# Graph attention on one core: whole-array TensorE products, and 5 instead of 7 tiles of 32 gathered by TensorE

## The chip, the cores and the metric

The kernel runs on one core of one Trainium2 chip. The metric is the device time of one execution in microseconds (us); a profiled execution gives the rows that are shown here. The engines are TensorE (PE in the rows, its weight loads PEld), VectorE (DVE), ScalarE (ACT), GpSimd (POOL) and SyncE (SP, its DMA queue SPq).

## The reference, cut to what matters

```python
n, F, H, D = 6250, 64, 4, 16              # nodes, features, heads; 206250 edges, sorted by dst
Qh, Kh, Vh = x @ Wq.T + bq, x @ Wk.T + bk, x @ Wv.T + bv
Ee = edge_attr @ We.T + be
score = (Kh[src] * Qh[dst] * (1.0 / np.sqrt(D)) * Ee).sum(-1)      # per head
score = jnp.exp(jnp.clip(score, -5.0, 5.0))
msg = Vh[src] * score[..., None]
wV = jax.ops.segment_sum(msg, dst, num_segments=n)
return _layernorm(x + wV)
```

All data is float32. Each edge needs the k and v rows of its source node (at random places of a table) and the q row of its destination (edges are sorted by destination, so these lie close together).

## The kernel before, in words

The 206250 edges are cut into 1612 tiles of 128 edges, and these into 202 groups of 8 tiles; the last group has 4. The program has three parts.

**The head.** TensorE computes k, v and q for all nodes in 7 chunks; k and v go to a table in HBM (`kv_table`, 128 float32 values a node) and q to another (`q_table`, three bfloat16 parts a node whose sum is the float32 value). ScalarE and VectorE split q into these parts chunk by chunk (`second_part`, `third_part`, L477 and L572). SP stores the chunks (`store_q`, L352) and at L369 waits until all 7 have landed, before it loads the windows of q for the first groups. GpSimd issues the first 17 gathers already here (`EARLY`). A barrier of all engines ends the head.

**The main part** works through the groups in a fixed order, with every engine's program written out by hand as a loop over four groups (slots 0 to 3; TensorE's and VectorE's loop over eight). For each group `g`:

- The k and v rows of the sources come in two ways. Most of the 8 tiles are gathered from `kv_table` by an indirect DMA that GpSimd issues, one instruction for each tile of 128 rows (`gather`, L290; the instruction is L293). The last `PE_OF[slot]` tiles of the group (2, 2, 2, 1 in the four slots) are not gathered from HBM: VectorE makes one-hot matrices of the source numbers (L882), TensorE picks blocks of x rows with them (`gather_x`, 14 products of 448 columns, L744 and L745), VectorE selects the row in the block (L894, L900), TensorE turns the rows (L754) and multiplies them by the k and v weights (`project`, L762 and L764), and ScalarE copies the result into `kv`. In all 346 tiles go this way and 1266 through GpSimd.
- TensorE computes the edge term (`multiply_edges`, L700 and L704) and fetches q rows out of the 64-node window of the group with a one-hot matrix (`fetch_q`, L719). These products use 64 of the array's 128 rows each, two halves beside each other; `fetch_q` has one product for each of the three parts of q.
- VectorE multiplies k, q and the edge term (L931, L937), sums per head (L942), clips (L946), and after ScalarE's exponential (L844) multiplies v by the score (`msg`, L953).
- TensorE sums the messages per destination (`sum_messages`, L733; 64 of the array's columns for each product, even and odd tiles in two halves), and VectorE adds the sums into `acc`.

GpSimd's gathers for group `g` wait for the indices and for `msg` of group `g - 4`, which frees the slot. VectorE's first product for a group (L931) waits for the group's gathers to land:

```python
pool.wait_ge(msg_made, g - SLOTS + 1)
...
dve.wait_ge(kv_gathered[slot], 16 * gathered(slot, i))
```

**The tail** turns `acc`, normalises each node's row and stores the output.

Of the kernel before, what the change touches and what calls it, by code (L numbers as in the profile page):

```python
# [5 lines left out]
F32 = mybir.dt.float32  # L6
# [6 lines left out]
ds = bass.ds  # L13
# [34 lines left out]
PE_OF = (2, 2, 2, 1)  # L48
PE_BEFORE = (0, 2, 4, 6)
# [10 lines left out]
def gnn_kernel(nc, xT, x_nodes, x_blocks, w_kvq, We_t, be_row, src_tab, src_rows, src_cols, dst_tab,  # L60
               dst_rows, dst_first, attr, out):
    ctx = ExitStack()
    with ctx:
# [6 lines left out]
        def sem(name):  # L70
# [4 lines left out]
        q_table = nc.dram_tensor("q_table", [NPAD, 3 * F], BF16, kind="Internal").ap()  # L75
# [11 lines left out]
        w_half = sb("w_half", [P, 2 * F], F32)  # L87
# [9 lines left out]
        be_sb = sb("be_sb", [P, PAIRS, F], BF16)  # L97
        b_kv = sb("b_kv", [P, 2 * F], BF16)
        we_sb = sb("we_sb", [P, F], F32)
# [5 lines left out]
        q_win = sb("q_win", [P, SLOTS, 3, F], BF16)  # L105
# [6 lines left out]
        q_rest = sb("q_rest", [P, 2, CH, F], F32, first)  # L112
# [4 lines left out]
        part_row = sb("part_row", [P, 3], F32, first)  # L117
# [21 lines left out]
        edge_ps = [ps(f"edge_ps{i}", [P, 2, 2, PAIRS, F], F32) for i in range(2)]  # L139
# [4 lines left out]
        spent_q = [edge_ps[i][:, 0, 1, :, :].rearrange("p k f -> p (k f)") for i in range(2)]  # L144
# [4 lines left out]
        edge_banks = [edge_ps[i][:, half, :, :, :].rearrange("p a k f -> p a (k f)")  # L149
                      for half in range(2) for i in range(2)]  # L150
# [6 lines left out]
        def edge_pairs(slot, what, n):  # L157

            return edge_ps[slot % 2][:, :, what, 0:n // 2, :]

        def by_half(a):

            return a.rearrange("p (k h) f -> p h k f", h=2)

        def q_stage(c):

            part = kv_stage[:, c * CH:(c + 1) * CH, :].rearrange("p t f -> p (t f)").bitcast(BF16)
            return part[:, 0:CH * 3 * F].rearrange("p (t s f) -> p t s f", s=3, f=F)
# [35 lines left out]
        q_part0 = sem("q_part0")  # L204
        q_rested = sem("q_rested")
        q_part1 = sem("q_part1")
# [33 lines left out]
        ee_made = sem("ee_made")  # L240
# [22 lines left out]
        assert len(pass_sems) == 6 * SLOTS + 27  # L263
# [62 lines left out]
        with nc.Block() as block:  # L326
            @block.sync
            def _(sp):
# [11 lines left out]
                q_rows = q_table.rearrange("(p t) (s f) -> p t s f", t=NT, s=3)  # L340
# [7 lines left out]
                sp.dma_start(we_sb[0:F, :], We_t).then_inc(we_loaded, 16)  # L348
                sp.dma_start(we_sb[F:2 * F, :], We_t).then_inc(we_loaded, 16)
                sp.dma_start(w_half[0:F, :], w_kvq[0:F, 0:2 * F]).then_inc(we_loaded, 16)  # L350
                sp.dma_start(w_half[F:2 * F, :], w_kvq[0:F, 0:2 * F]).then_inc(we_loaded, 16)
                def store_q(c):  # L352
                    sp.wait_ge(q_staged, c + 1)
                    sp.dma_start(q_rows[:, c * CH:(c + 1) * CH, :, :], q_stage(c)).then_inc(q_stored, 16)
# [27 lines left out]
            def _(pool):  # L382
                pool.memset(ones[:, :], 1.0).then_inc(ones_made, 1)
                pool.wait_ge(ones_made, 1)
                for c in range(DVE_ONES, CHUNKS):
# [24 lines left out]
                pool.tensor_tensor(part_row[:, :], ident[:, 0:3], ident[:, F:F + 3], ALU.add).then_inc(be_step, 1)  # L410
                pool.wait_ge(be_step, 5)
                pool.tensor_scalar(be_rows[:, 0, :], be_parts[:, 0, :], part_row[:, 0:1], None, ALU.mult).then_inc(be_step, 1)
                pool.tensor_scalar(be_rows[:, 1, :], be_parts[:, 1, :], part_row[:, 1:2], None, ALU.mult).then_inc(be_step, 1)
                pool.wait_ge(be_step, 7)
                pool.tensor_tensor(be_rows[:, 0, :], be_rows[:, 0, :], be_rows[:, 1, :], ALU.add).then_inc(be_step, 1)
                pool.wait_ge(be_step, 8)
                pool.tensor_scalar(be_rows[:, 1, :], be_parts[:, 2, :], part_row[:, 2:3], None, ALU.mult).then_inc(be_step, 1)
                pool.wait_ge(be_step, 9)
                pool.tensor_tensor(be_sb[:, :, :], be_rows[:, 0:1, 0:F].to_broadcast([P, PAIRS, F]),
                                   be_rows[:, 1:2, 0:F].to_broadcast([P, PAIRS, F]), ALU.add).then_inc(be_step, 1)  # L420
                pool.tensor_tensor(b_kv[:, :], be_rows[:, 0, F:3 * F], be_rows[:, 1, F:3 * F], ALU.add).then_inc(be_step, 1)
                pool.wait_ge(be_step, 11)
# [8 lines left out]
            def _(pe):  # L431
# [24 lines left out]
                for c in range(CHUNKS):  # L456
                    if c >= len(q_banks):
                        pe.wait_ge(q_rested, c - 2)
# [11 lines left out]
            def _(act):  # L470
# [24 lines left out]
            def _(dve):  # L495
                dve.memset(zero[:, :], 0.0).then_inc(zero_set, 1)
                dve.memset(eps[:, :], EPS).then_inc(zero_set, 1)
                for c in range(DVE_ONES):
# [4 lines left out]
                                  ALU.mult).then_inc(wq_scaled, 1)  # L503
                base_b = base_f[:, :].unsqueeze(2).to_broadcast([P, G, T])
# [67 lines left out]
                def third_part(c):  # L572
                    dve.wait_ge(q_part1, c + 1)
                    dve.tensor_tensor(q_stage(c)[:, :, 2, :], q_rest[:, c % 2, :, :],
                                      q_stage(c)[:, :, 1, :], ALU.subtract).then_inc(q_staged, 1)

# [3 lines left out]
                for c in range(CHUNKS):  # L580
                    dve.wait_ge(q_part0, c + 1)
                    if c >= 2:
                        dve.wait_ge(q_staged, c - 1)
                    dve.tensor_tensor(q_rest[:, c % 2, :, :],
                                      bank(q_banks[c % 3], CH * F).rearrange("p (t f) -> p t f", f=F),
                                      q_stage(c)[:, :, 0, :], ALU.subtract).then_inc(q_rested, 1)
                    if c >= 1:
                        third_part(c - 1)
# [7 lines left out]
                    elif c == 5:  # L596
                        find_bases()
                third_part(CHUNKS - 1)

                dve.scalar_tensor_tensor(out=dst_neg[:, :, :], in0=base_b, scalar=minus_general[:, :],  # L600
                                         in1=dst_neg[:, :, :], op0=ALU.mult, op1=ALU.add).then_inc(dst_step, 1)
                for parity in range(2):
                    dve.tensor_scalar(node_of[parity], node_of_i[:, :], ROUND, None, ALU.add).then_inc(constants_made, 1)
# [20 lines left out]
        onehot_t = sb("onehot_t", [P, 2, PAIRS * P], BF16, middle)  # L624
# [7 lines left out]
        with nc.Fori(0, passes) as this_pass:  # L632
            with nc.Block() as block:
                @block.sync
                def _(sp):
                    def load_next(g, i, slot):
# [8 lines left out]
                        sp.wait_ge(ee_made, 2 * (g - SLOTS + 1))  # L645
# [506 lines left out]
```

## Time and profile before

| | us |
|---|---|
| median of 3 runs | 1644.2 |
| range of the runs | 1643.62 to 5152.95 |
| profiled execution, time | 1644.29 |
| profiled execution, span of its instructions | 1642.5 |
| TensorE busy / VectorE busy / GpSimd busy | 1567.5 / 1429.7 / 1217.1 |

The span is what the rows below lie in; 1.8 us of the profiled execution's time lie around it. The busy times count an engine's instructions from start to end; for TensorE the end is modelled, and a product's end overlaps the start of the next one. The rows that the prediction uses are in a section of their own below.

### The profile page before, as it was taken

To read this page: it belongs to the slowest core of one execution; us is meant where nothing else is said; L and a number is where in the kernel's file an instruction comes from. 1 tells how busy PE (TensorE), PEld (TensorE's weight loads), DVE (VectorE), ACT (ScalarE), POOL (GpSimd) and SP (SyncE) were. 2 spreads that over 40 slices of the span, in tenths; PEclk is the share of its full clock that TensorE was granted. 3 is DMA by queue.
4 is the path that set the end of the run, shared out by engine and by line. 5 is a ranking of instruction groups with operands and counts; after the bars stand their busy time and mean duration, and the time that the engine had idled before them with its cause. 6 is when DMAs were issued, how large, how long until landed. Compare 5 with 4: busy or idle time off the path is not lost. (4 is left out here: it accounts for less than half of the span.)

```text
span 1642.5 us, 58065 instructions
## 1 busy us (share of the span) xinstructions
PE 1567.5 (95%) x18046; PEld 1406.9 (86%) x18046; DVE 1429.7 (87%) x2542; ACT 931.0 (57%) x2857; POOL 1217.1 (74%) x1298
## 2 busy tenths in 40 slices
PE   6599999999999999999999999999999999999993
PEld 6598898898888888888888888888888888888883
DVE  6598998998998898888988888889888989888985
ACT  3555655655655655655655555555555565565562
POOL 6677777777777777777777777777777777777774
PEclk8799999999999999999999999999999999999995
DMA  9755555555555555555555655555555555555541
GB/s 298 172 147 143 141 147 140 146 142 141 143 143 141 137 139 149 139 136 149 140 139 137 147 140 138 140 145 141 141 137 145 143 138 138 150 140 136 144 119 61
DMA packets 197529, 236.36 MB, mean 144 GB/s; under 512 B 95864, under 2 KB 122592, under 8 KB 197312
## 3 DMA queue, kind: packets, MB, share of 16 engines
q1 hardware_dynamic: 156992, 152.99, 32.8%
q0 software_dynamic: 40512, 83.05, 22.2%
q8 instruction: 14, 0.23, 0.1%
q14 instruction: 11, 0.09, 0.0%
HBM read 228.46 MB, written 7.40 MB: 144 GB/s over the span
## 5 line engine op out<-in xcount | busy, mean ns | idle before, releaser
L293 POOL DMA_INDIRECT kv<-kv_table,idx x1266 | 1199.4, 947 | 394.4 <-issue 384.3
L744 PE MATMUL xg_bank<-x_hi,src_onehot 128*128 128x448 f32 x2422 | 903.0, 373 | 7.2 <-DVE src_onehot L882 0.8
L745 PE MATMUL xg_bank<-x_lo,src_onehot 128*128 128x448 f32 x2422 | 882.3, 364 | 0.0
L744 PEld LDWEIGHTS xg_bank<-x_hi,src_onehot 128*128 128x128 f32 x2422 | 454.3, 188 | 54.1 <-issue 11.9
L745 PEld LDWEIGHTS xg_bank<-x_lo,src_onehot 128*128 128x128 f32 x2422 | 454.9, 188 | 32.8
L821 ACT ACTIVATE distance<-iota_w,dst_neg 128x64 f32<-128x64 f32 x1612 | 429.1, 341 | 0.0
L882 DVE TENSOR_TENSOR src_onehot<-r_row,xg_bank 128x896 fp32r<-128x896 f32 x346 | 372.7, 1077 | 0.0
L894 DVE SCALAR_TENSOR_TENSOR x_sel<-iota_v,src_block,xg_bank 128x448 f32<-128x448 f32 x346 | 234.3, 677 | 63.7 <-PE xg_bank L745 56.5
L847 ACT COPY xg_t_sb<-turn_sum 128x128 f32<-128x128 f32 x198 | 52.5, 265 | 367.0 <-PE turn_sum L754 353.2
L900 DVE TENSOR_REDUCE xg_sb<-x_sel 128x64 f32<-128x448 f32 x346 | 214.5, 620 | 11.9
L704 PE MATMUL edge_ps<-we_sb,attr_sb 64*128 64x64 f32 x3224 | 215.0, 269 | 0.0
L931 DVE TENSOR_TENSOR kq<-kv,edge_ps 128x512 f32<-128x512 f32 x202 | 138.2, 684 | 85.9 <-DMA kv<-kv_table,idx 73.9
L704 PEld LDWEIGHTS edge_ps<-we_sb,attr_sb 64*128 64x128 f32 x3224 | 203.2, 189 | 1.7
L844 ACT ACTIVATE edge_ps<-edge_ps 128x32 f32<-128x32 f32 x202 | 36.7, 182 | 256.2 <-DVE edge_ps L946 244.7
L733 PEld LDWEIGHTS turn_sum<-onehot,msg 128*64 128x64 f32 x3224 | 111.8, 139 | 61.3 <-issue 54.9
L733 PE MATMUL turn_sum<-onehot,msg 128*64 128x64 f32 x3224 | 139.8, 230 | 15.5 <-DVE acc L919 15.5
L807 ACT ACTIVATE dst_square<-dst_row,minus_row 128x512 f32<-128x512 int32 x202 | 143.6, 711 | 16.0 <-PEq L326 16.0
L812 ACT ACTIVATE onehot_t<-dst_square 128x512 bf16<-128x512 f32 x202 | 127.3, 630 | 23.1
L953 DVE TENSOR_TENSOR msg<-kv,edge_ps 128x512 f32<-128x512 f32 x202 | 136.9, 678 | 3.6 <-ACT edge_ps L844 3.6
L942 DVE TENSOR_REDUCE edge_ps<-kqe 128x32 f32<-128x512 f32 x202 | 137.6, 681 | 0.1
L937 DVE TENSOR_TENSOR kqe<-kq,edge_ps 128x512 f32<-128x512 f32 x202 | 135.7, 672 | 0.1
L832 ACT ACTIVATE onehot<-distance 128x512 f32<-128x512 f32 x202 | 127.6, 632 | 10.4
(113 smaller groups left out, 961.1 us busy)
## 6 DMA issues: line engine op xcount, KB each, us to landing
attr_sb<-attr SPq DMA_DIRECT2D x201, 256.0 KB
dst_row<-dst_rows SPq DMA_DIRECT2D x402, 128.0 KB
kv<-kv_table,idx POOLq DMA_INDIRECT x1266
r_row<-r_table SPq DMA_DIRECT2D x148, 128.0 KB
q_win<-q_table SPq DMA_DIRECT2D x404, 24.0 KB
idx<-src_tab SPq DMA_DIRECT2D x206, 4.0 KB, 4.1
r_row<-r_table SPq DMA_DIRECT2D x50, 64.0 KB
kv_table<-kv_stage SPq DMA_DIRECT2D x7, 448.0 KB, 6.2
```

The source lines that it names most:

```text
L293: pool.indirect_dma_start(out=kv[:, slot, t, :], out_offset=None, in_=kv_table, in_offset=bass.IndirectOffsetOnAxis(ap=idx[:, slot, t:t + ...
L704: mm = pe.matmul(edge_ps[slot % 2][:, half, 0, k, :], attr_sb[halves[half], slot, k * P:(k + 1) * P], we_sb[halves[half], :], start=False, ...
L733: mm = pe.matmul(sum_ps[half, slot % 2, 0:W], msg[:, slot % 2, t, :], onehot[:, slot, t, :], start=(t < 2), stop=(t >= n - 2))
L744: pe.matmul(xg, src_onehot[:, parity, u, :], x_hi[:, u, :], start=(u == 0), stop=False)
L745: mm = pe.matmul(xg, src_onehot[:, parity, u, :], x_lo[:, u, :], start=False, stop=(u == U - 1))
L807: act.activation(dst_square[:, 0:n], dst_row[:, slot, 0:n], ACT.Square, bias=minus_row[:, ds(g, 1)]).then_inc(dst_squared, 1)
L821: made = act.activation(distance[:, t, :], iota_w[:, :], ACT.Square, bias=dst_neg[:, ds(g, 1), t:t + 1].rearrange("p o t -> p (o t)"))
L882: dve.tensor_tensor(src_onehot[:, parity, :, :], r_row[:, slot, k:k + 1, :].to_broadcast([P, U, P]), node_of[parity].unsqueeze(2).to_broad ...
L894: dve.scalar_tensor_tensor(out=x_sel[:, :, :].rearrange("p f v -> p (f v)"), in0=iota_v[:, :], scalar=src_block[:, ds(q, 1)], in1=bank(xg_ ...
L900: dve.tensor_reduce(xg_sb[:, j % 2, k, :], x_sel[:, :, :], AX_X, ALU.add).then_inc(x_summed, 1)
L931: dve.tensor_tensor(by_half(kq[:, 0:n, :]), by_half(kv[:, slot, 0:n, 0:F]), edge_pairs(slot, 1, n), ALU.mult).then_inc(kq_made, 1)
L942: dve.tensor_reduce(score[slot % 2][:, 0:n * H], kqe[:, 0:n, :].rearrange("p t (h d) -> p (t h) d", d=D), AX_X, ALU.add).then_inc(score_su ...
```

## The change

`PE_OF` goes from (2, 2, 2, 1) to (2, 1, 1, 1): of every 32 tiles (four groups) TensorE gathers 5 instead of 7, and GpSimd 27 instead of 25. q is kept as one float32 value instead of three bfloat16 parts, so the splitting steps in the head go. The products that used half of the array's rows or columns take the whole array: two tiles lie on top of each other in the 128 rows, and the weights beside them are block-diagonal with zeros (`we_pair`, `w_pair`, and `q_win` with zeroed halves); `sum_messages` multiplies two tiles' messages by two tiles' one-hot matrices and uses two of the four blocks that come out.

```diff
-PE_OF = (2, 2, 2, 1)
-PE_BEFORE = (0, 2, 4, 6)
+PE_OF = (2, 1, 1, 1)
+PE_BEFORE = (0, 2, 3, 4)
...
-        q_table = nc.dram_tensor("q_table", [NPAD, 3 * F], BF16, kind="Internal").ap()
+        q_table = nc.dram_tensor("q_table", [NPAD, F], F32, kind="Internal").ap()
...
-            rows = q_table[ds(base, W), :].rearrange("n (s f) -> n s f", s=3)
-            sp.dma_start(q_win[0:W, slot, :, :], rows).then_inc(q_loaded[slot], 16)
-            sp.dma_start(q_win[W:2 * W, slot, :, :], rows).then_inc(q_loaded[slot], 16)
+            for half in range(2):
+                sp.dma_start(q_win[half * W:(half + 1) * W, slot, half, :], q_table[ds(base, W), :])\
+                  .then_inc(q_loaded[slot], 16)
...
+                sp.wait_ge(pairs_zeroed, 3)
...
-                def second_part(c):
-                    act.wait_ge(q_rested, c + 1)
-                    act.copy(q_stage(c)[:, :, 1, :], q_rest[:, c % 2, :, :]).then_inc(q_part1, 1)
-
...
-                    act.copy(q_stage(c)[:, :, 0, :], bank(q_banks[c % 3], CH * F)
-                             .rearrange("p (t f) -> p t f", f=F)).then_inc(q_part0, 1)
-                    if c >= 1:
-                        second_part(c - 1)
-                second_part(CHUNKS - 1)
+                    act.copy(q_stage(c), bank(q_banks[c % 3], CH * F).rearrange("p (t f) -> p t f", f=F))\
+                       .then_inc(q_staged, 1)
...
+                dve.memset(we_pair[:, :, :], 0.0).then_inc(pairs_zeroed, 1)
+                dve.memset(w_pair[:, :, :], 0.0).then_inc(pairs_zeroed, 1)
+                dve.memset(q_win[:, :, :, :], 0.0).then_inc(pairs_zeroed, 1)
...
-                        for half in range(2):
-                            pe.matmul(edge_ps[slot % 2][:, half, 0, 0:n, :], ones[halves[half], :],
-                                      be_sb[halves[half], 0:n, :], start=True, stop=False)
+                        ee = edge_rows(slot, 0, 2 * n).rearrange("p t f -> p (t f)")
+                        pe.matmul(ee, ones[:, :], be_sb[:, 0:2 * n, :].rearrange("p t f -> p (t f)"), start=True, stop=False)
                         for k in range(n):
-                            for half in range(2):
-                                mm = pe.matmul(edge_ps[slot % 2][:, half, 0, k, :],
-                                               attr_sb[halves[half], slot, k * P:(k + 1) * P],
-                                               we_sb[halves[half], :], start=False, stop=(k == n - 1))
-                                if k == n - 1:
-                                    mm.then_inc(ee_made, 1)
+                            pe.matmul(ee[:, k * P:(k + 1) * P], attr_sb[:, slot, k * P:(k + 1) * P],
+                                      we_pair[:, :, :].rearrange("p h f -> p (h f)"), start=False, stop=(k == n - 1))
...
-                            for s in range(3):
-                                for half in range(2):
-                                    rows = slice(half * W, (half + 1) * W)
-                                    mm = pe.matmul(edge_ps[slot % 2][:, half, 1, k, :],
-                                                   onehot_t[rows, slot % 2, k * P:(k + 1) * P], q_win[rows, slot, s, :],
-                                                   start=(s == 0), stop=(s == 2))
-                                    if k == n - 1 and s == 2:
-                                        mm.then_inc(qe_made, 1)
+                            mm = pe.matmul(qe[:, k * P:(k + 1) * P], onehot_t[:, slot % 2, k * P:(k + 1) * P],
+                                           q_win[:, slot, :, :].rearrange("p h f -> p (h f)"), start=True, stop=True)
+                        mm.then_inc(qe_made, 1)
...
-                        for t in range(n):
-                            half = slice(t % 2 * F, (t % 2 + 1) * F)
-                            mm = pe.matmul(sum_ps[half, slot % 2, 0:W], msg[:, slot % 2, t, :],
-                                           onehot[:, slot, t, :], start=(t < 2), stop=(t >= n - 2))
+                        for t in range(0, n, 2):
+                            mm = pe.matmul(sum_ps[:, slot % 2, :], msg[:, slot % 2, t:t + 2, :].rearrange("p t f -> p (t f)"),
+                                           onehot[:, slot, t:t + 2, :].rearrange("p t w -> p (t w)"),
+                                           start=(t == 0), stop=(t == n - 2))
...
-                        for n, half in enumerate(halves):
-                            pe.matmul(turn_sum[:, n, 3, :], ones[half, :], b_kv[half, :], start=True, stop=False)
-                        for n, half in enumerate(halves):
-                            pe.matmul(turn_sum[:, n, 3, :], xg_t_sb[half, :], w_half[half, :], start=False, stop=True)\
-                              .then_inc(kv_projected, 1)
+                        pe.matmul(rows, ones[:, :], b_kv[:, 0:k, :].rearrange("p k n -> p (k n)"), start=True, stop=False)
+                        pe.matmul(rows, xg_t_sb[:, :], w_pair[:, 0:k, :].rearrange("p k n -> p (k n)"), start=False, stop=True)\
+                          .then_inc(kv_projected, 1)
```

GpSimd's loop over four groups, before; each row of DMAs is one group's gathers, `x6` meaning six instructions one behind the other:

```order
39 L293 DMA kv<-kv_table,idx 128x128 x6
40 L674 REGISTER_ALU
41 L293 DMA kv<-kv_table,idx 128x128 x6
42 L674 REGISTER_ALU
43 L293 DMA kv<-kv_table,idx 128x128 x6
44 L674 REGISTER_ALU
45 L293 DMA kv<-kv_table,idx 128x128 x7
```

These are 25 gathers in four groups. The same loop in the changed kernel:

```order
38 L283 DMA kv<-kv_table,idx 128x128 x6
39 L647 REGISTER_ALU
40 L283 DMA kv<-kv_table,idx 128x128 x7
41 L647 REGISTER_ALU
42 L283 DMA kv<-kv_table,idx 128x128 x7
43 L647 REGISTER_ALU
44 L283 DMA kv<-kv_table,idx 128x128 x7
```

Two of the four groups have one gather more, 27 in all; nothing else has come between the gathers.

TensorE's products of one step between two runs of `gather_x`, before, in a step for a group with two tiles gathered by TensorE: turn of the rows, sum of the messages, projection (two rows), edge term (two rows), q; a row's `x8` counts products:

```order
61 L754 MATMUL turn_sum<-ident,xg_sb 128x128
62 L733 MATMUL turn_sum<-onehot,msg 64x64 x8
63 L762 MATMUL turn_sum<-b_kv,ones 128x128 x2
64 L764 MATMUL turn_sum<-w_half,xg_t_sb 128x128 x2
65 L700 MATMUL edge_ps<-be_sb,ones 128x256 x2
66 L704 MATMUL edge_ps<-we_sb,attr_sb 128x64 x8
67 L719 MATMUL edge_ps<-q_win,onehot_t 128x64 x24
```

Behind the turn these are 46 products on half the array. The same place in the changed kernel, in a step with one tile gathered by TensorE:

```order
47 L717 MATMUL turn_sum<-ident,xg_sb 128x128
48 L695 MATMUL turn_sum<-onehot,msg 128x128 x4
49 L725 MATMUL turn_sum<-b_kv,ones 128x128
50 L726 MATMUL turn_sum<-w_pair,xg_t_sb 128x128
51 L672 MATMUL edge_ps<-be_sb,ones 128x512
52 L674 MATMUL edge_ps<-we_pair,attr_sb 128x128 x4
53 L684 MATMUL edge_ps<-q_win,onehot_t 128x128 x4
```

The order of the work has stayed; behind the turn there are now 15 wider products on the whole array.

## Rows read from the trace of the kernel before

**Rows 1.** The page: busy time, share of the span and instructions of each engine.

```profile
PE 1567.5 (95%) x18046; PEld 1406.9 (86%) x18046; DVE 1429.7 (87%) x2542; ACT 931.0 (57%) x2857; POOL 1217.1 (74%) x1298
```

**Rows 2.** Waits: engine, line, released by: us in total, times, longest.

```profile
POOL kv L293 <- issue: 384.3, 1236, 7.9
...
DVE kq L931 <- DMA kv<-kv_table,idx: 73.9, 64, 6.6
...
POOL kv L293 <- DVE msg L953: 8.6, 28, 0.3
```

**Rows 3.** Line L293: duration min/median/max in ns, first and last start.

```profile
L293 POOL DMA_INDIRECT kv<-kv_table,idx x1266: 938/944/3187, 24.1 to 1615.7; - x181
```

**Rows 4.** Timeline of GpSimd: first and last gather of the main part.

```profile
57.54 0.94 POOL L293 DMA_INDIRECT kv<-kv_table,idx  x1 [7.91 <-issue]
...
1615.70 0.95 POOL L293 DMA_INDIRECT kv<-kv_table,idx  x1 [0.30 <-issue]
```

**Rows 5.** Timeline of GpSimd: gathers near the end of the head.

```profile
44.94 0.94 POOL L293 DMA_INDIRECT kv<-kv_table,idx  x1 [0.30 <-issue]
...
47.43 0.95 POOL L293 DMA_INDIRECT kv<-kv_table,idx  x1 [0.30 <-issue]
```

**Rows 6.** Busy times there: PE, PEld, DVE, ACT, POOL, granted clock, DMA share, GB/s.

```profile
43.90:49.60 5.70, 0.00 (x0) 0.00 (x0) 0.00 (x0) 0.00 (x0) 4.48 (x5) 0.50 0.37 88
```

**Rows 7.** Timeline of TensorE: one step and the two gathered tiles behind it.

```profile
804.82 0.27 PE L754 MATMUL turn_sum<-ident,xg_sb 128*128 128x128 f32 x1
...
807.37 0.47 PE L744 MATMUL xg_bank<-x_hi,src_onehot 128*128 128x448 f32 x1
...
813.14 0.27 PE L754 MATMUL turn_sum<-ident,xg_sb 128*128 128x128 f32 x1
```

**Rows 8.** Busy times while TensorE computes k and v, columns as in Rows 6.

```profile
8.00:12.00 4.00, 4.00 (x38) 4.00 (x38) 1.25 (x3) 1.57 (x3) 0.00 (x0) 1.00 1.04 248
```

**Rows 9.** Groups by line: VectorE's work for tiles gathered by TensorE.

```profile
L882 DVE TENSOR_TENSOR src_onehot<-r_row,xg_bank 128x896 fp32r<-128x896 f32 x346 | 372.7, 1077 | 0.0
L894 DVE SCALAR_TENSOR_TENSOR x_sel<-iota_v,src_block,xg_bank 128x448 f32<-128x448 f32 x346 | 234.3, 677 | 63.7 <-PE xg_bank L745 56.5
...
L900 DVE TENSOR_REDUCE xg_sb<-x_sel 128x64 f32<-128x448 f32 x346 | 214.5, 620 | 11.9
```

**Rows 10.** Waits of SP's queue.

```profile
SPq L369 <- DMA q_table<-kv_stage: 7.2, 1, 7.2
...
SPq L354 <- DVE kv_stage L574: 4.3, 5, 1.6
```

**Rows 11.** Timeline of SP: last stores of q, first load of a window.

```profile
31.90 1.98 SPq L354 DMA_DIRECT2D q_table<-kv_stage  x3
...
44.15 0.51 SPq L314 DMA_DIRECT2D q_win<-q_table  x1
```

**Rows 12.** DMA issues: count and size of the stores of q.

```profile
q_table<-kv_stage SPq DMA_DIRECT2D x7, 336.0 KB
```

**Rows 13.** Busy times by stretch, head, columns as in Rows 6.

```profile
20.00:24.00 4.00, 4.00 (x38) 4.00 (x37) 3.96 (x7) 2.83 (x6) 2.60 (x5) 1.00 0.88 318
24.00:28.00 4.00, 2.69 (x23) 2.58 (x22) 3.96 (x12) 1.20 (x3) 3.13 (x3) 0.92 0.79 250
28.00:32.00 4.00, 3.04 (x15) 2.85 (x14) 3.09 (x12) 1.92 (x4) 3.27 (x3) 0.50 1.00 325
...
40.00:44.00 4.00, 0.00 (x0) 0.00 (x0) 3.42 (x1) 0.36 (x1) 3.50 (x2) 0.50 0.83 286
```

**Rows 14.** Busy times by stretch, main part and its end, columns as in Rows 6.

```profile
100.00:1590.00 1490.00, 1473.77 (x17038) 1320.29 (x17037) 1333.50 (x2351) 866.16 (x2687) 1126.38 (x1194) 1.00 0.55 142
```

**Rows 15.** The same view, the last groups.

```profile
1596.00:1600.00 4.00, 1.82 (x37) 1.52 (x33) 3.12 (x7) 3.30 (x11) 3.09 (x4) 1.00 0.23 60
1600.00:1604.00 4.00, 1.00 (x35) 0.88 (x33) 0.76 (x3) 2.65 (x9) 3.08 (x4) 1.00 0.20 53
1604.00:1608.00 4.00, 2.95 (x38) 2.87 (x40) 2.36 (x6) 1.56 (x6) 3.00 (x4) 0.54 0.19 54
```

More of the change, by code:

```diff
@@ L136, in gnn_kernel @@
         cols_block = sb("cols_block", [P, 2, Q], F32, first)
-        edge_ps = [ps(f"edge_ps{i}", [P, 2, 2, PAIRS, F], F32) for i in range(2)]
+        edge_ps = [ps(f"edge_ps{i}", [P, 2, T, F], F32) for i in range(2)]
         xg_banks = [ps(f"xg_bank{i}", [P, 4, P], F32) for i in range(2)]
@@ L143, in gnn_kernel @@
         turn_bank, sum_ps = turn_sum[:, 0, :, :], turn_sum[:, 1, :, :]
-        spent_q = [edge_ps[i][:, 0, 1, :, :].rearrange("p k f -> p (k f)") for i in range(2)]
+        spent_q = [edge_ps[i][:, 1, :, :].rearrange("p t f -> p (t f)") for i in range(2)]
         p_ps = [b[:, 0:T * H] for b in spent_q]
@@ L148, in gnn_kernel @@
         node_of = [b[:, 3, F * V - 3 * P:F * V - 3 * P + U] for b in xg_banks]
-        edge_banks = [edge_ps[i][:, half, :, :, :].rearrange("p a k f -> p a (k f)")
-                      for half in range(2) for i in range(2)]
+        edge_banks = [edge_ps[i][:, what, :, :] for what in range(2) for i in range(2)]
         kv_banks = edge_banks
@@ L155, in bank, with edge_rows @@
             return b[:, :, :].rearrange("p a b -> p (a b)")[:, 0:n]
[L157 to L163, printed above, removed]
+        def edge_rows(slot, what, n):
+            return edge_ps[slot % 2][:, what, 0:n, :]
         def q_stage(c):
-            part = kv_stage[:, c * CH:(c + 1) * CH, :].rearrange("p t f -> p (t f)").bitcast(BF16)
-            return part[:, 0:CH * 3 * F].rearrange("p (t s f) -> p t s f", s=3, f=F)
+            part = kv_stage[:, c * CH:(c + 1) * CH, :].rearrange("p t f -> p (t f)")
+            return part[:, 0:CH * F].rearrange("p (t f) -> p t f", f=F)
         def kv_part(c, half):
@@ L347, in _ @@
                 sp.dma_start(src_cols_i[:, :], src_cols).then_inc(src_loaded, 16)
[L348 to L351, printed above, removed]
+                sp.wait_ge(pairs_zeroed, 3)
+                for half in range(2):
+                    rows = slice(half * F, (half + 1) * F)
+                    sp.dma_start(we_pair[rows, half, :], We_t).then_inc(we_loaded, 16)
+                    sp.dma_start(w_pair[rows, half, :], w_kvq[0:F, 0:2 * F]).then_inc(we_loaded, 16)
                 def store_q(c):
                     sp.wait_ge(q_staged, c + 1)
-                    sp.dma_start(q_rows[:, c * CH:(c + 1) * CH, :, :], q_stage(c)).then_inc(q_stored, 16)
+                    sp.dma_start(q_rows[:, c * CH:(c + 1) * CH, :], q_stage(c)).then_inc(q_stored, 16)
                 store_q(0)
@@ L457, in _ @@
                     if c >= len(q_banks):
-                        pe.wait_ge(q_rested, c - 2)
+                        pe.wait_ge(q_staged, c - 2)
                     for k in range(CH):
@@ L759, in project @@
                         pe.wait_ge(x_turned_kept, g - (PE_FROM - 1))
[L760 to L765 removed]
+                        k = pe_tiles(g, j % SLOTS)
+                        rows = turn_bank[:, 2:2 + k, :].rearrange("p k n -> p (k n)")
+                        pe.matmul(rows, ones[:, :], b_kv[:, 0:k, :].rearrange("p k n -> p (k n)"), start=True, stop=False)
+                        pe.matmul(rows, xg_t_sb[:, :], w_pair[:, 0:k, :].rearrange("p k n -> p (k n)"), start=False, stop=True)\
+                          .then_inc(kv_projected, 1)
                     def step(g, i, j, odd):
```

80 lines of the change are left out of this document (30 added, 50 removed).

## The prediction

> **What bounds the kernel now.** The page comes first, and it misleads: TensorE is busy for 95% of the span, VectorE for 87%, GpSimd for 74% [rows 1], so TensorE looks like the bound. The busy time of GpSimd leaves out what lies between its instructions, so I went on to the waits. There GpSimd's gathers wait 384.3 us in 1236 pieces for "issue", which means for nothing that the profile shows; for VectorE's messages, the one thing that could hold a gather back in the main part, they wait 8.6 us in 28 pieces of 0.3 [rows 2]. A gap of 0.30 us stands ahead of a gather whoever is named as its releaser, and the gather takes 0.944 us in the median [rows 3]. So the reader should see GpSimd as a chain without holes: the first gather of the main part starts at 57.54 and the last at 1615.70 [rows 4]. Of the 1266 gathers 17 are the head's, so 1249 lie in the main part, and 1558.16 us / 1248 steps = 1.2485 us a gather. That is the sum of 0.944 and 0.30 with nothing over: over 1558 us GpSimd never stops. On the other side VectorE waits for gathers to land, 73.9 us in 64 pieces [rows 2].
>
> The other engines come close, but not up to it. Four groups take GpSimd 25 x 1.2485 = 31.2 us. TensorE needs 5.77 us for two gathered tiles (807.37 to 813.14), 2.89 each, and 2.55 us for the rest of a step (804.82 to 807.37) [rows 7]: 7 x 2.89 + 4 x 2.55 = 30.4 us. It shows as busy nearly all the time [rows 14] because the modelled ends of its products cover small waits. The bound of the main part is GpSimd's issue of gathers, with TensorE 0.8 us in four groups behind it.
>
> **The change part by part.** *Gathers.* TensorE gathers 5 x 50 - 3 = 247 tiles instead of 346 (the 3 are those of the first two groups, which it doesn't serve); the 99 others become gathers of GpSimd, 1365 in all. All 99 lie in the main part, since the head still issues 17. Each costs 1.2485 us on the chain that sets the end: 99 x 1.2485 = **+123.6 us**. Is the price of a gather its own, or made by what runs beside it? In the head, from 43.9 to 49.6 us, VectorE, TensorE and ScalarE are all idle [rows 6], and two steps there take 47.43 - 44.94 = 2.49 us, 1.245 each [rows 5]. With everything else asleep a gather costs the same, so taking work off the others will not make it cheaper; and DMA is at 0.55 of its time in the main part [rows 14], so there is room for the rows. Only the head, with the DMA engines at 0.79 to 1.05, has gathers of up to 3.187 us [rows 3].
>
> *TensorE.* It loses 99 tiles of 2.89 us. What it gets instead is the whole-array form, which the trace of before has only in the head: products of 128 x 128 by 128 columns in float32, 38 instructions in 4.00 us at a granted clock of 1.00, 0.105 us each [rows 8], and two instructions to a product. Sums, edge term and q are 4 products each: 3 x 8 x 0.105 = 2.52 us. The bias of the edge term has 512 columns; 448 take 2.89 / 14 = 0.206, so 0.24. Projection and its bias are 2 x 0.105 + 0.06 = 0.27 for one tile, twice that for two, and the turn takes up to 0.27 [rows 7]. A step costs 3.30 us with one tile and 3.57 with two, against 2.55: the whole array is dearer here, above all for q. Four groups: 5 x 2.89 + 3 x 3.30 + 3.57 = 27.9 us, against 27 x 1.2485 = 33.7 for GpSimd. TensorE's distance to the bound grows from 0.8 to 5.8 us, so none of this reaches the end. I bound it both ways: if the products cost what the old ones did, TensorE needs 24.7 us; to take over it would need 33.7, and step costs of 4.8 instead of 3.4.
>
> *VectorE.* Three instructions a tile go, 1.077 + 0.677 + 0.620 = 2.37 us [rows 9], 235 us in 99 tiles. It waited for gathers before and will wait longer; worth nothing at the end. ScalarE's copies shrink too, at 57% busy [rows 1].
>
> *The head.* Splitting q into parts goes, and with it SP's waits of 4.3 us for the third part; the stores of q shrink from 336 KB to 224 KB a chunk. What sets the end of the head is SP: it waits 7.2 us at L369 for the stores to land [rows 10], which were issued until 33.88, and loads the first window at 44.15 [rows 11]; then come the windows, and the barrier. The DMA engines are at 0.83 to 1.00 from 28 to 44 us, moving 286 to 325 GB/s [rows 13]. 7 x 112 KB = 784 KB less [rows 12] is 2.5 to 2.8 us of that. Before it, from 20 to 28 us, 0.12 and 0.21 of the time was free, 1.3 us that earlier stores can use. I take **-3.0 us**, near the bytes' price; the ends are 0 (the other loads of the head land as late as now) and -7.2 (the whole wait goes).
>
> Three things are added there. VectorE zeroes three tensors of up to 512 columns; by the nearest rows, 0.62 to 1.08 us for 448 to 896 columns [rows 9], at most 3 us, and it is busy for 1.25 of 4.00 us at that place [rows 8], so the copies of k and v are late by under a microsecond if at all. GpSimd writes a larger bias, one such instruction's time more. Both could only delay the head's 17 gathers, and GpSimd is idle for 7.91 us behind these [rows 4]. SP's new wait for the zeros has the stores of q queued behind it, and the zeros are long there. All this: 0. The windows of q are two DMAs as before.
>
> *The tail.* From the end of the last gather, 1616.65, to the end of the span, 25.85 us, everything waits for that gather: unchanged, 0.
>
> The sum, on the profiled execution of 1644.3 us (0.1 above the median of the runs): 1644.3 + 123.6 - 3.0 = **1764.9 us**, 7.3% slower.
>
> **The rivals.** *TensorE's clock falls.* TensorE will wait some 5.8 us in every four groups; before, it hardly waited and kept a granted clock of 1.00, its 2.4 GHz, over the 1490 us of the main part [rows 14]. At the end of that part it was busy for 1.82 and then 1.00 of 4 us, still at 1.00, and only then fell to 0.50, which is 1.2 GHz [rows 15]; in the head it fell after a stretch in which it was busy for 2.69 of 4 us with narrow products [rows 13]. Afterwards its busy share would be 27.9 / 33.7 = 0.83, lowest in a step with one tile, (2.89 + 3.30) / 8.74 = 0.71, in between those cases. What falls to the lower level doubles, so TensorE becomes the bound when over (33.7 - 27.9) / 27.9 = 0.21 of its work is done there; at 0.3 four groups take 36.3 us, 50 x 2.6 = 130 us more, 1895 us. Against it: a TensorE at the lower level stops waiting, and so earns the clock back. In a sentence of its own: the Trainium skill ("TensorE: Matmul & The Clock Gate", HAM oscillation) says that waits between bursts of products can bring the clock down again and again, which speaks against this change; by that rule the time would be this rival's, and the trace shows such a fall only where TensorE was idle far longer than a step would leave it (busy 1.00 of 4.00 us) [rows 15]. 0.07.
>
> *Gathers get cheaper, and the kernel is not slower.* The place is GpSimd's main stretch: if VectorE's work stretched the gathers, 235 us less of it would shorten them. It decides from (1558.2 + 3.0) / 1347 = 1.159 us a gather, where the time is that of before; at 27.9 / 27 = 1.03 TensorE takes over, and four groups take 3.3 us less than now, 1644 - 165 - 3 = 1476 us. For it speaks only that VectorE is so busy; against it the 1.245 us beside idle engines. 0.03.
>
> *The whole-array products are far dearer than in the head.* If each of their 24 to 28 instructions in a step took 0.06 us more, TensorE would reach 33.7; at double the price (four groups 27.9 + 13.4 = 41.3) the time would be 1765 + 50 x 7.6 = 2145. Against it stands the same product, with other weights each time, at 0.105 us in the head [rows 8]. 0.02.
>
> **How the numbers follow.** The forecast has 0.88. Its own range is 1758 to 1772: the head between 0 and -7, and 0.002 us on the mean of 1347 steps. Most of what is left lies above, so the range reaches to 1785, a little way into the clock's case, and to 1756 below. A measurement of this kernel tells about 2% from no change, 33 us; nothing of the forecast or of the two rivals above it lies under that. The cheaper gathers give the rest: faster 0.02, within 2% 0.02, slower 0.96.
>
> **What would show it.** In the changed kernel's profile: 1365 gathers at a median of 0.94 us with 0.30 us between them and no wait for `msg`; the first of the main part at about 54.5 us; the last one 1347 x 1.2485 = 1681.8 us later, at about 1736; TensorE busy for a smaller share than 95% with waits of 1 to 3 us in the steps with one tile, VectorE near 1195 us busy and waiting for gathers in most groups; a granted clock of 1.00 throughout. It is wrong if a gather's step moves away from 1.25 us, or if GpSimd is seen to wait for VectorE, with TensorE at the lower clock or at dearer products behind it.

## The result, and the profile after

The changed kernel takes 1767.46 us (median of 8 runs, 1766.6 to 1768.37) against 1644.09 us beside it: a ratio of 1.075, with an interval of 1.0737 to 1.0762. It is 7.5% slower; the prediction was 1764.9. (One run of the kernel before, at 5152.95 us, was disturbed and stays out of the comparison.) The profiled execution took 1768.72 us, its span 1766.9.

The page of the changed kernel, its line of busy times, which answers to [rows 1]:

```profile
PE 1498.0 (85%) x9465; PEld 1348.0 (76%) x9566; DVE 1206.8 (68%) x2234; ACT 913.6 (52%) x2850; POOL 1312.9 (74%) x1396
```

Three of the engines are less busy in a longer span. Only GpSimd is busy for longer in us, and its share is the same 74%; read alone, the page names no bound. The waits of the changed kernel (us in total, times, longest), against [rows 2]:

```profile
DVE kq L893 <- DMA kv<-kv_table,idx: 435.9, 175, 6.6
POOL kv L283 <- issue: 421.1, 1362, 6.3
PEld turn_sum L695 <- DVE acc L881: 136.9, 92, 2.0
```

The gathers' line in the changed kernel (duration min/median/max in ns), against [rows 3]:

```profile
L283 POOL DMA_INDIRECT kv<-kv_table,idx x1365: 940/945/4070, 24.1 to 1739.4; - x195
```

VectorE's wait for gathers to land has gone from 73.9 to 435.9 us. TensorE, which hardly waited, now waits on VectorE's `acc`, which VectorE runs behind the product that waits for the gathers (L893). In 1362 of 1365 cases GpSimd's gathers wait for nothing but issue. The chain is the same as before, with 99 more links. Its ends in the timeline of GpSimd, the last gather of the head, the first and the last of the main part, against [rows 4, 5]:

```profile
49.13 0.94 POOL L283 DMA_INDIRECT kv<-kv_table,idx  x1 [0.30 <-issue]
56.41 0.94 POOL L283 DMA_INDIRECT kv<-kv_table,idx  x1 [6.33 <-issue]
...
1739.41 0.95 POOL L283 DMA_INDIRECT kv<-kv_table,idx  x1 [0.30 <-issue]
```

From 56.41 to 1739.41 lie 1347 steps of 1.2494 us. Now TensorE, in the timeline of one step of the changed kernel (start, duration, and in brackets the wait ahead), against [rows 7]:

```profile
800.50 1.16 PE L695 MATMUL turn_sum<-onehot,msg 128*128 128x128 f32 x8 [1.15 <-DVE acc L881]
801.74 0.23 PE L725 MATMUL turn_sum<-b_kv,ones 128*128 128x128 bf16 x1
801.80 0.44 PE L726 MATMUL turn_sum<-w_pair,xg_t_sb 128*128 128x128 f32 x2
802.30 1.05 PE L674 MATMUL edge_ps<-we_pair,attr_sb 128*128 128x128 f32 x8
803.19 1.06 PE L684 MATMUL edge_ps<-q_win,onehot_t 128*128 128x128 f32 x8
804.59 0.47 PE L707 MATMUL xg_bank<-x_hi,src_onehot 128*128 128x448 f32 x1 [0.34 <-DVE src_onehot L844]
```

Eight instructions of sums, edge term or q take 1.05 to 1.16 us, and TensorE waits 1.15 and 0.34 us within one step. Its clock over 1600 us of the main part, in a row with the columns of [rows 6], against [rows 14]:

```profile
100.00:1700.00 1600.00, 1394.22 (x8756) 1249.56 (x8851) 1114.38 (x2046) 843.84 (x2664) 1209.79 (x1281) 1.00 0.49 129
```

The granted clock is 1.00 in the mean, its 2.4 GHz. In the head, SP's waits, against [rows 10]:

```profile
SPq L312 <- DMA r_table<-rows_block: 1.4, 1, 1.4
...
SPq L360 <- DMA q_table<-kv_stage: 0.8, 1, 0.8
```

And SP's timeline there, against [rows 11]:

```profile
32.07 0.30 SPq L357 DMA_DIRECT2D r_table<-rows_block  x1
32.42 6.37 SPq L292 DMA_DIRECT2D attr_sb<-attr  x1
38.83 1.25 SPq L296 DMA_DIRECT2D dst_row<-dst_rows  x2
41.89 3.02 SPq L304 DMA_DIRECT2D q_win<-q_table  x4
46.35 0.34 SPq L312 DMA_DIRECT2D r_row<-r_table  x1
```

The wait for the stores of q fell from 7.2 to 0.8 us, but one issue behind them took 6.37 us, and the first window loads at 41.89 instead of 44.15: 2.26 us earlier. Then a wait of 1.4 us for `r_table` (made from the source numbers of the tiles that TensorE gathers) appears, which before had landed in time. The main part starts 1.13 us earlier (57.54 to 56.41). The next section shows that the long issue and the wait for `r_table` come with the new split and not with the smaller q.

### The profile page after: what moved, and what is told of

Same layout as the page of the kernel before. It is cut to its first block and busy times, and to the rows that moved or that the text cites. A ratio compares the mean times of both kernels' runs of the same rounds, so it can differ in the third digit from the quotient of the medians.

```text
span 1766.9 us, 39534 instructions
## 1 busy us (share of the span) xinstructions
PE 1498.0 (85%) x9465; PEld 1348.0 (76%) x9566; DVE 1206.8 (68%) x2234; ACT 913.6 (52%) x2850; POOL 1312.9 (74%) x1396
## 3 DMA queue, kind: packets, MB, share of 16 engines
q0 software_dynamic: 43680, 89.54, 20.5%
## 5 line engine op out<-in xcount | busy, mean ns | idle before, releaser
L707 PE MATMUL xg_bank<-x_hi,src_onehot 128*128 128x448 f32 x1729 | 653.1, 378 | 19.3 <-DVE src_onehot L844 18.1
L708 PE MATMUL xg_bank<-x_lo,src_onehot 128*128 128x448 f32 x1729 | 635.0, 367 | 0.0
L893 DVE TENSOR_TENSOR kq<-kv,edge_ps 128x512 f32<-128x512 f32 x202 | 138.5, 686 | 464.8 <-DMA kv<-kv_table,idx 435.9
L707 PEld LDWEIGHTS xg_bank<-x_hi,src_onehot 128*128 128x128 f32 x1729 | 324.9, 188 | 57.9 <-issue 24.3
L708 PEld LDWEIGHTS xg_bank<-x_lo,src_onehot 128*128 128x128 f32 x1729 | 325.1, 188 | 27.1
L695 PE MATMUL turn_sum<-onehot,msg 128*128 128x128 f32 x1612 | 227.1, 284 | 124.0 <-DVE acc L881 123.0
L695 PEld LDWEIGHTS turn_sum<-onehot,msg 128*128 128x128 f32 x1612 | 198.1, 193 | 159.1 <-DVE acc L881 136.9
L674 PE MATMUL edge_ps<-we_pair,attr_sb 128*128 128x128 f32 x1612 | 216.1, 278 | 34.8 <-ACT onehot_t L774 29.2
L674 PEld LDWEIGHTS edge_ps<-we_pair,attr_sb 128*128 128x128 f32 x1612 | 215.4, 194 | 13.1
L684 PE MATMUL edge_ps<-q_win,onehot_t 128*128 128x128 f32 x1612 | 214.9, 277 | 0.0
L684 PEld LDWEIGHTS edge_ps<-q_win,onehot_t 128*128 128x128 f32 x1612 | 198.5, 194 | 0.0
```

What stands on the lines that cost most here:

```text
L674: pe.matmul(ee[:, k * P:(k + 1) * P], attr_sb[:, slot, k * P:(k + 1) * P], we_pair[:, :, :].rearrange("p h f -> p (h f)"), start=False, st ...
L684: mm = pe.matmul(qe[:, k * P:(k + 1) * P], onehot_t[:, slot % 2, k * P:(k + 1) * P], q_win[:, slot, :, :].rearrange("p h f -> p (h f)"), s ...
L695: mm = pe.matmul(sum_ps[:, slot % 2, :], msg[:, slot % 2, t:t + 2, :].rearrange("p t f -> p (t f)"), onehot[:, slot, t:t + 2, :].rearrange ...
L707: pe.matmul(xg, src_onehot[:, parity, u, :], x_hi[:, u, :], start=(u == 0), stop=False)
L708: mm = pe.matmul(xg, src_onehot[:, parity, u, :], x_lo[:, u, :], start=False, stop=(u == U - 1))
L893: dve.tensor_tensor(kq[:, 0:n, :], kv[:, slot, 0:n, 0:F], edge_rows(slot, 1, n), ALU.mult).then_inc(kq_made, 1)
```

## The experiments

Theory: the end is set by max(GpSimd's gathers, TensorE's steps) in every four groups, and the change takes GpSimd from 25 to 27 gathers of 1.25 us. The rivals were TensorE's own costs and clock, and a price of a gather that depends on its surroundings.

**split_only: the kernel before with the new split alone.** Products, q in three parts and the head are the old ones.

```diff
-PE_OF = (2, 2, 2, 1)
-PE_BEFORE = (0, 2, 4, 6)
+PE_OF = (2, 1, 1, 1)
+PE_BEFORE = (0, 2, 3, 4)
```

> The kernel before with the split of the tiles alone changed (TensorE gathers 5 of 32 instead of 7); every product keeps its old form. If the number of GpSimd's gathers sets the time: 99 more at 1.2485 us, 1644 + 123.6 = 1768 us, with no change in the head. If the whole-array form of the products (or the float32 q) is what costs, the time stays at 1644 us or falls, since TensorE and VectorE lose work here.

Measured: 1768.69 us, ratio 1.0758 [1.0741, 1.0774]: the whole loss comes with these two lines. Its page (busy times, and the granted clock in 40 slices) shows something that was not expected:

```profile
PE 1439.2 (81%) x16363; PEld 1259.1 (71%) x16363; DVE 1213.8 (69%) x2245; ACT 908.7 (51%) x2857; POOL 1312.1 (74%) x1397
...
PEclk7798998989898989999888899898999999999985
```

Its waits have for GpSimd:

```profile
POOL kv L293 <- issue: 422.9, 1361, 8.4
```

And one stretch of 4 us, and most of the main part (columns as in [rows 6]):

```profile
300.00:304.00 4.00, 3.49 (x16) 2.99 (x12) 1.11 (x2) 1.79 (x3) 3.09 (x4) 0.50 0.34 86
...
100.00:1600.00 1500.00, 1257.51 (x14347) 1096.24 (x14341) 1046.37 (x1919) 784.70 (x2501) 1133.98 (x1202) 0.91 0.50 131
```

TensorE's clock falls to 0.50, 1.2 GHz, again and again; its mean over the main part is 0.91. So the clock rival's mechanism exists, in this kernel, but it costs nothing here: with the old products TensorE needed 24.7 of 33.7 us (the prediction's bound), and what the slow stretches add fits into the rest. GpSimd still waits for issue alone.

I had expected no change in the head, and there is one. Two lines of SP's timeline, a long issue and the first window, and the first gather of the main part:

```profile
35.45 5.44 SPq L302 DMA_DIRECT2D attr_sb<-attr  x1
44.59 0.51 SPq L314 DMA_DIRECT2D q_win<-q_table  x1
58.47 0.94 POOL L293 DMA_INDIRECT kv<-kv_table,idx  x1 [8.41 <-issue]
```

With q's stores as large as before, SP's wait for them falls to 1.4 us all the same, the issue ahead of it takes 5.44 us, and a wait of 0.8 us for `r_table` appears. The main part starts 0.93 us later than in the kernel before.

**whole_only: the changed kernel with the old split.** Here the whole-array products have to carry 7 tiles of 32.

```diff
-PE_OF = (2, 1, 1, 1)
-PE_BEFORE = (0, 2, 3, 4)
+PE_OF = (2, 2, 2, 1)
+PE_BEFORE = (0, 2, 4, 6)
```

> The changed kernel with the old split (7 of 32 tiles by TensorE, 1266 gathers); products on the whole array and q in one part stay. If GpSimd's gathers alone set the time whatever TensorE costs: 1643 us, the time before less a microsecond of the head. If TensorE takes over, as its price by my sum says (four groups 7 x 2.89 + 3 x 3.57 + 3.30 = 34.2 us against GpSimd's 31.2): 1643 + 50 x 3.0 = 1793 us, and GpSimd is seen to wait for the messages.

Measured: 1771.16 us, ratio 1.0769 [1.0753, 1.0786]. TensorE takes over, at 22 us less than my price for it. Its page:

```profile
PE 1721.1 (97%) x10952; PEld 1608.4 (91%) x10952; DVE 1425.1 (80%) x2531; ACT 946.0 (53%) x2850; POOL 1217.4 (69%) x1297
```

GpSimd's waits:

```profile
POOL kv L283 <- issue: 359.8, 1092, 5.5
POOL kv L283 <- DVE msg L914: 146.9, 162, 1.3
```

The timeline of TensorE, two turns and the first product of `gather_x` between them:

```profile
804.57 0.27 PE L717 MATMUL turn_sum<-ident,xg_sb 128*128 128x128 f32 x1
...
808.03 0.45 PE L707 MATMUL xg_bank<-x_hi,src_onehot 128*128 128x448 f32 x1
...
813.78 0.27 PE L717 MATMUL turn_sum<-ident,xg_sb 128*128 128x128 f32 x1
```

The wait for `msg`, 8.6 us in the kernel before [rows 2], is 146.9: the sign that GpSimd is held by the others. A step with two tiles takes 808.03 - 804.57 = 3.46 us, its tiles 5.75; a step with one tile, from 820.17 to 823.42 in the same timeline, 3.25. In the old form, with q in three parts, a step took 2.55 us [rows 7]: for this work the whole array is the dearer form. Four groups: 7 x 2.875 + 3 x 3.46 + 3.25 = 33.75 us against GpSimd's 31.2, so 50 x 2.55 = 127 us more. So either half alone costs 125 or 127 us, and both together 123: the time follows the engine that needs most after the change, and the costs of two engines do not add up.

The head, in the same three lines as for `split_only`:

```profile
31.50 0.54 SPq L292 DMA_DIRECT2D attr_sb<-attr  x1
39.12 3.03 SPq L304 DMA_DIRECT2D q_win<-q_table  x4
54.68 0.94 POOL L283 DMA_INDIRECT kv<-kv_table,idx  x1 [5.53 <-issue]
```

With the smaller q and the old split there is no long issue and no wait for `r_table`. The first window loads 5.03 us earlier than in the kernel before and the main part starts 2.86 us earlier.

**Gathers left out.** Each leaves out the fetch of one tile in every group from the 5th to the 200th (196 gathers), or of two (392), in the kernel before or the changed one; products and sums run on old data. The core of the edit is the count of fetched tiles:

```diff
+        def fetched(g, slot):
+            return pool_tiles(g, slot) - (0 if isinstance(g, int) and not SLOTS <= g < PE_END else 1)
...
-            for t in range(first, min(end, pool_tiles(g, slot))):
+            for t in range(first, min(end, fetched(g, slot))):
```

> The kernel before without the last gather of each of the groups 4 to 199 (196 gathers left out; those tiles use old k and v rows, so the output is not the reference's). If nothing but GpSimd's count mattered: 196 x 1.2485 = 245 us less, 1399 us. My sum has TensorE only 0.8 us in four groups behind GpSimd, so I expect TensorE to take over at 30.4 us in four groups: 1644 - 49 x 0.8 = 1605 us, 1595 to 1625, with GpSimd waiting for messages.

> The changed kernel without the last gather of each of the groups 4 to 199 (196 gathers left out; those tiles use old k and v rows). GpSimd then needs 23 x 1.2495 = 28.7 us in four groups. TensorE's steps, as measured with the old split and the whole-array form (3.46 us with two tiles, 3.25 with one, 2.875 a tile), need 3 x 3.25 + 3.46 + 5 x 2.875 = 27.6 us. If GpSimd still sets the time: 1767 - 49 x 5.0 = 1522 us, up to 1540 with the waits that two nearly equal engines make for each other. If VectorE's or ScalarE's waits or the clock of TensorE hold it: far over 1540.

> The changed kernel without the last two gathers of each of the groups 4 to 199 (392 left out; those tiles use old k and v rows). GpSimd needs 19 x 1.2495 = 23.7 us in four groups, TensorE 27.6. TensorE should take over: 1767 - 49 x (33.7 - 27.6) = 1468 us, 1465 to 1490, with GpSimd waiting for messages. If the count of gathers still set the time: 1767 - 392 x 1.2495 = 1278 us.

Measured, one run each: 1618.36, 1522.07 and 1487.62 us. GpSimd's waits in `before_skip1`:

```profile
POOL kv L297 <- issue: 270.6, 855, 6.5
POOL kv L297 <- DVE msg L957: 264.1, 188, 1.7
```

In `after_skip1`, where the wait for `msg` comes in pieces of at most 0.3 us, the gap that stands ahead of every gather:

```profile
POOL kv L287 <- issue: 343.4, 1107, 6.3
POOL kv L287 <- DVE msg L918: 17.4, 57, 0.3
```

In `after_skip2`:

```profile
POOL kv L287 <- DVE msg L918: 252.8, 187, 1.9
POOL kv L287 <- issue: 235.7, 742, 6.3
```

That it is TensorE that holds the messages back shows in VectorE's waits for its products, in `before_skip1` and in `after_skip2`:

```profile
DVE x_sel L898 <- PE xg_bank L749: 96.0, 147, 0.9
...
DVE kq L897 <- PE edge_ps L688: 120.2, 152, 3.8
```

TensorE is busy for 97% and 96% of the span there, VectorE for 88% and 81%. The same 196 gathers are worth 26 us before and 245 us after: 1.252 us each after, where TensorE stood far behind GpSimd, and little before, where it stood close behind. Since 49 times four groups were shortened, TensorE's need can be read: before 31.2 - 25.8 / 49 = 30.7 us (predicted 30.4), after 33.7 - 279.8 / 49 = 28.0 (27.9 in the prediction; 27.6 by the steps of `whole_only`, and `after_skip2` is 20 us over the 1468 that follow from these).

**What a gather is paid for.** In the changed kernel each gather fetches half: 64 of 128 values of 128 rows (`half_bytes`, the place of v holds ones), or whole rows for 64 of 128 edges (`half_rows`, the rest is one). In `half_bytes` the edit cuts the table into twice as many rows and leaves the indices as they are, so the 64 values are not the k of the edge's source, as expected below, but half a row of another node; the bytes are halved (44.82 instead of 89.54 MB on GpSimd's queue), and that is what the run asks.

```diff
-                    out=kv[:, slot, t, :], out_offset=None, in_=kv_table,
+                    out=kv[:, slot, t, 0:F], out_offset=None, in_=kv_table.rearrange("n (h f) -> (n h) f", h=2),
```
```diff
-                    out=kv[:, slot, t, :], out_offset=None, in_=kv_table,
-                    in_offset=bass.IndirectOffsetOnAxis(ap=idx[:, slot, t:t + 1], axis=0))\
+                    out=kv[0:W, slot, t, :], out_offset=None, in_=kv_table,
+                    in_offset=bass.IndirectOffsetOnAxis(ap=idx[0:W, slot, t:t + 1], axis=0))\
```

> The changed kernel, but each gather fetches only the 64 values of k of its 128 rows; v is set to one for the gathered tiles, so half of the gathered data is left out. It asks what the 1.2494 us of a gather go by, of which the whole result of this study is made. If by the rows for which the instruction makes transfers (128 as before), or by the instruction: 0.94 us and 0.30 between two gathers, the same 1.249 us a gather, 1767 us within 5. If by the bytes that are moved: 0.47 + 0.30 = 0.77 us a gather, 27 of them 20.9 us in four groups; TensorE takes over at the floor of some 28 us that it showed with 8 gathers less in four groups, and the time is some 1470 to 1490 us.

> The changed kernel, but each gather fetches whole rows for only 64 of its 128 edges; k and v of the other edges are set to one, so half of the gathered data is left out. If the 0.94 us go by the rows: some 0.47 + 0.30 = 0.77 us a gather, 20.9 us in four groups, and TensorE takes over, 1470 to 1490 us. If they are a fixed price of the instruction: 0.94 us as before, 1767 us within 5. Between the two, a gather of 0.6 to 0.8 us would say that part is fixed and part goes by rows: 27 x (0.7 + 0.3) = 27 us in four groups is already under TensorE's floor, so the time would be 1470 to 1490 us then too, and the duration of the row tells the two apart.

Measured, one run each: 1765.94 and 1705.48 us. The gathers' line of `half_bytes` (duration min/median/max in ns):

```profile
L283 POOL DMA_INDIRECT kv<-kv_table,idx x1365: 940/944/3698, 25.3 to 1737.4; - x195
```

The same of `half_rows`:

```profile
L283 POOL DMA_INDIRECT kv<-kv_table,idx x1365: 889/897/3997, 27.0 to 1675.7; - x195
```

The first and the last gather of the main part of `half_rows`:

```profile
56.59 0.90 POOL L283 DMA_INDIRECT kv<-kv_table,idx  x1 [5.09 <-issue]
...
1675.72 0.90 POOL L283 DMA_INDIRECT kv<-kv_table,idx  x1 [0.31 <-issue]
```

Bytes cost nothing. Of rows I had expected either half of the duration or nothing, and it is near the second, though the time is 62 us under that case's 1767: half the rows take 1619.13 / 1347 = 1.2020 us instead of 1.2494, so 0.047 us are the rows' and the rest is the instruction's. If rows cost in proportion (an estimate from these two points), 128 of them are 0.09 of 1.25 us. The price of the change is a price of instructions.

**How much the head hides.** The prediction said that GpSimd's 7.91 us of idle time at the end of the head [rows 4] would cover small delays. Three kernels, made from the one before, move gathers there: 2 in `early3`, 5 in the others; `early_acc` also loads `acc` ahead of the windows of q.

```diff
-EARLY = (T, T, 1)
+EARLY = (T, T, 6)
```

That is `early_before`; `early3` has (T, T, 3). `early_acc` has (T, T, 6) and this:

```diff
+                sp.dma_start(acc[:, :], x_nodes).then_inc(acc_loaded, 16)
                 load_window(sp, 0, 0)
...
-                sp.dma_start(acc[:, :], x_nodes).then_inc(acc_loaded, 16)
```

> The kernel before with 5 more gathers issued in the head, in the 7.9 us in which GpSimd is idle behind its 17 gathers there, and 5 fewer in the main part; nothing else changes. If the chain of gathers from the start of the main part to its end sets the time: 5 x 1.2485 = 6.2 us less, 1638 us. If the main part is held by something else (TensorE at 95%), or the head grows by the gathers: 1644 us or more.

> The kernel before with 2 more gathers in the head instead of 5. With 5 more the head became 7 us longer: SP waited 5.6 us for the others at its end, with the DMA engines full of the load of acc, which starts at about 55 us. If GpSimd's part of the head ends only when its gathers have landed, and theirs were stuck behind acc: 2 more end at 52.1 us, before acc's load starts, and the main part loses 2 x 1.2485 = 2.5 us: 1641.5 us. If each gather in the head lengthens the head by itself: 1644 us or more.

> The kernel before with 5 more gathers in the head, and the load of acc issued ahead of the windows of q, at about 44 us, when the DMA engines have room, instead of behind them at 55 us. If acc's load is what the last gathers of the head waited behind: the head ends 1 to 2 us later than in the kernel before, 5 gathers fewer in the main part save 6.2 us, 1639 to 1640 us. If GpSimd needs some 7 us behind its last gather whatever runs beside it: 1650 us, as with the 5 gathers alone.

Measured: `early_before` 1650.88 us, ratio 1.0042 [1.0028, 1.0055]; `early3` 1641.73, 0.9987 [0.9978, 0.9996]; `early_acc` 1644.43, 1.0002 [0.9993, 1.0012]. GpSimd's timeline in `early3`, the last gather of the head and the first of the main part:

```profile
51.93 0.94 POOL L293 DMA_INDIRECT kv<-kv_table,idx  x1 [0.30 <-issue]
57.76 0.94 POOL L293 DMA_INDIRECT kv<-kv_table,idx  x1 [4.89 <-issue]
```

The same of `early_before`:

```profile
55.19 0.95 POOL L293 DMA_INDIRECT kv<-kv_table,idx  x1 [0.30 <-issue]
64.31 0.94 POOL L293 DMA_INDIRECT kv<-kv_table,idx  x1 [8.18 <-issue]
```

And SP's wait at the barrier of `early_before`, 1.2 us in `early3`:

```profile
SPq L326 <- PEq L326: 5.6, 1, 5.6
```

GpSimd's timeline in `early_acc`, where SP waits 5.7 us at the barrier:

```profile
55.03 0.94 POOL L293 DMA_INDIRECT kv<-kv_table,idx  x1 [0.30 <-issue]
63.52 0.94 POOL L293 DMA_INDIRECT kv<-kv_table,idx  x1 [7.55 <-issue]
```

Two gathers more fit in for 0.22 us, as I had expected; five push the start of the main part by 6.77 us, more than the 6.2 that they save there. Now SP waits at the barrier; that it waits for GpSimd is argued by exclusion, as the only engine that the edit gives more to do. So idle time ahead of a barrier was no free cover, and `early3`, at 1641.73, is the fastest kernel of this study that computes the whole result, by 2.4 us. `early_acc` came out between its two cases. Moving `acc` away did not bring the start of the main part back (63.52), but that does not rule out that the last gathers of the head wait behind other transfers: the DMA share is 0.95 and 0.85 from 52 to 56 and from 56 to 60 us in `early_acc`, and 1.04 from 56 to 64 in `early_before`. What holds GpSimd for some 7.5 us behind its last gather there stays open, and so does a part of `early_before`: its profiled execution took 1645.87 us, 5 less than its other runs, and no trace shows those. In `early_acc` all runs lie at 1643.4 to 1645.64, so the place of `acc`'s load may matter for these 5 us.

## Why the prediction was right, point by point

- *What bounds.* Right: max of the two engines; `split_only`, `whole_only` and the gathers left out each show GpSimd or TensorE on top where the sums of the prediction put them. TensorE's distance grew from 0.5 (31.2 - 30.7) to 5.7 us (predicted: from 0.8 to 5.8).
- *Gathers, +123.6.* 99 more at 1.2485, and the price stayed where it was: 1.2494 with VectorE busy for 68% of the span instead of 87%. The 0.0009 us on 1347 steps are +1.2 us. The head's gathers beside idle engines [rows 5, 6] were the row that decided this; `half_bytes` adds that the price does not go by bytes.
- *TensorE.* 3.30 and 3.57 us a step were 0.05 and 0.11 too dear (3.25 and 3.46); in all, 28.0 instead of 27.9. None of it reaches the end, as said; at 7 tiles it does (`whole_only`).
- *Head, -3.0.* The term that was mis-sized: -1.1 us. The prediction priced the smaller q alone and left out that the new split also changes the head. `whole_only`, with the smaller q and the old split, starts the main part 2.86 us earlier, `split_only`, with the new split alone, 0.93 later, with SP's long issue and its wait for `r_table`. The two do not add up to -1.1 exactly, and starts of the same head differ by almost as much: `before_skip1`, whose head is that of the kernel before, starts its main part at 56.70 instead of 57.54. That the windows came 2.26 us earlier, near the bytes' 2.5 to 2.8, is luck: in `whole_only` they come 5.03 earlier. Why SP's issue takes 5 to 6 us with the new split is not shown. The sum followed only one of SP's waits to its end; with a wait removed, the next one on the same engine has to be looked up.
- *The cover of 7.91 us.* Harmless here, since GpSimd was not late, but wrong as an argument: cover of 2.5 us is there (`early3`), 6.2 us is not (`early_before`).
- *Tail, 0.* From the end of the last gather to the end of the span 26.5 us instead of 25.85: +0.7.
- *The sum.* 1764.9 + 1.2 + 1.9 + 0.7 = 1768.7, the profiled execution's 1768.72.
- *The rivals.* Cheaper gathers and dear products did not come. The clock kept 1.00 in the changed kernel, as forecast, but partly by luck: in `split_only`, with the same split, it fell to 0.50 again and again (0.91 in the mean). The prediction's reading that the trace shows falls only where TensorE was idle for long was wrong: in the head of the kernel before the clock fell in and behind a stretch with 2.69 of 4 us busy [rows 13], and in `split_only` it fell from 1.00 in the 4 us from 324, behind 3.37 of 4 us busy. The Trainium skill's rule ("TensorE: Matmul & The Clock Gate", HAM oscillation), that waits between bursts bring the clock down again and again, is not borne out in the changed kernel, which has one fall in its main part; `split_only` shows that it can happen in this very schedule. It cost nothing there. Whether that is because a slow TensorE stops waiting, as the prediction argued, or only because TensorE had some 9 of 33.7 us to spare, is not shown.

## What to carry to other kernels

Where two engines are within some per cent of each other, price a change as the maximum of both after it: the two halves of this change lost 7.6% and 7.7%, both together 7.5%, and work moved to the engine that bounds is paid in full, at that engine's price of an instruction. An engine at 74% busy can be the bound; the wait "issue" with equal gaps shows it, and leaving out some of its instructions proves it, up to the point where the next engine takes over. An instruction that is paid by the piece is made cheaper by having fewer of them, not by smaller ones.

## What the runs showed of the hardware that was not expected

- A gather's price hardly depends on what it fetches: 0.944 us for 128 rows of 512 or of 256 bytes, 0.897 for 64 rows, each with 0.30 us ahead of it.
- The granted clock fell to 0.50 in many stretches of `split_only` (TensorE busy for 1257.51 of 1500 us, half-array products, mean clock 0.91) and was 1.00 in the mean in the changed kernel (1394.22 of 1600 us, whole-array products), with one fall, to 0.82 and 0.75 in the 4 us from 1576 and from 1580. The busy shares, 0.84 and 0.87, are close; what tells the two apart was not tried.
- At the end of the head GpSimd resumes some us after its last gather even where the other engines wait for the barrier. Where SP waits for 1.2 us or more there, the gap is 5.09 and 5.53 us with the 17 gathers of the head (`half_rows`, `whole_only`), 4.89 with 2 more (`early3`), and 8.18 and 7.55 with 5 more (`early_before`, `early_acc`). The 7.91 us of the kernel before [rows 4] and the 6.33 of the changed one say nothing of GpSimd: SP comes last there (its wait is 0.2 us). The cause was not found.
